# A three-layer graph attention kernel: where the final power of two enters Y of groups 5 to 7, and the order of the first block of layers 1 and 2

**Profiler page.** How to read it: one execution, slowest core, us unless ns; L and a number is a source line. 1 busy time by engine, 2 the same in 40 slices (tenths; PEclk the granted TensorE clock), 3 DMA queues, 4 the chain that set the end, 5 groups by cost and what they waited for, 6 DMA issues and landing times.

```text
span 692.0 us, 16459 instructions
## 1 busy us (share of the span) xinstructions
PE 593.0 (86%) x6515; PEld 564.9 (82%) x6515; DVE 600.1 (87%) x1372; ACT 513.0 (74%) x925; POOL 74.8 (11%) x79
## 2 busy tenths in 40 slices
PE   3647689978888778979999999979889999999975
PEld 2537678868788667869999999968879999999974
DVE  6899899999999987899789999988898877887672
ACT  4578899969889897648676788788666668566850
POOL 5000010121311211020011112110010000000000
PEclk9998999999999998999999999999989999999998
DMA  8984698869797400000000000000010000000000
GB/s 320 349 346 178 242 377 339 309 224 353 282 340 266 178 2 17 2 16 17 18 16 2 17 17 17 2 17 2 1 32 2 24 25 24 8 20 24 9 1 17
DMA packets 16200, 76.96 MB, mean 111 GB/s; under 512 B 3002, under 2 KB 4346, under 8 KB 7930
## 3 DMA queue, kind: packets, MB, share of 16 engines
q1 hardware_dynamic: 11776, 69.34, 26.3%
q10 hardware_dynamic: 4346, 6.56, 3.2%
HBM read 74.79 MB, written 1.10 MB: 110 GB/s over the span
## 4 chain that ended last, share of the span: by engine, by line
PE 52%; DVE 24%; ACT 11%; issue 7%; POOL 3%; DMA 3%; DVEq 0%; ACTq 0%; POOLq 0%
PE ps L511 47%; ACT signs L746 9%; DVE room L1312 3%; PE ps L468 3%; DVE room L1292 2%; POOL small L631 2%; DMA U<-u_rows_dram 2%; DVE S L1202 2%; DVE oddbits L935 1%; DVE mask L935 1%; DVE hn L1250 1%; DVE yf L1023 1%; DVE yf L1029 1%; PE ps L454 1%; DVE num L1216 1%
## 5 line engine op out<-in xcount | busy, mean ns | idle before, releaser
L746 ACT ACTIVATE signs<-U,vc 128x512 int8<-128x512 f32 x672 | 421.3, 710 | 15.6 <-DMA U<-u_rows_dram 6.9
L511 PE MATMUL ps<-Y,room 128*128 128x195 bf16 x4096 | 371.8, 250 | 58.3 <-DVE room L1292 30.1
L511 PEld LDWEIGHTS ps<-Y,room 128*128 128x128 fp8e4 x4096 | 354.5, 98 | 71.1 <-issue 54.5
L1312 DVE SCALAR_TENSOR_TENSOR room<-mask,signs 128x512 uint32<-128x512 uint32 x182 | 128.7, 707 | 34.3 <-issue 21.8
L1292 DVE SCALAR_TENSOR_TENSOR room<-mask,room 128x512 uint32<-128x512 uint32 x182 | 127.6, 701 | 1.0
L511 PE MATMUL ps<-room 128*128 128x195 bf16 x1024 | 95.5, 252 | 9.5 <-DVE room L1292 4.0
L511 PEld LDWEIGHTS ps<-room 128*128 128x128 fp8e4 x1024 | 89.7, 99 | 12.3 <-issue 6.0
L511 PE MATMUL ps<-Yodd,room 128*128 128x195 bf16 x1024 | 90.2, 247 | 2.0 <-DVE room L1292 2.0
L511 PEld LDWEIGHTS ps<-Yodd,room 128*128 128x128 fp8e4 x1024 | 87.4, 97 | 2.8 <-DVE room L1292 2.5
L1202 DVE TENSOR_REDUCE S<-ps 128x260 f32<-128x780 f32 (+1 forms) x54 | 44.9, 873 | 21.0 <-PE ps L511 20.7
L1141 DVE TENSOR_SCALAR signs<-U,nvc 128x512 uint8<-128x512 f32 x96 | 47.4, 494 | 0.0
(11 more groups left out here) (133 smaller groups left out, 402.9 us busy)
## 6 DMA issues: line engine op xcount, KB each, us to landing
room<-adj_dram SPq DMA_DIRECT2D x64, 1024.0 KB, 7.0
U<-u_rows_dram ACTq DMA_DIRECT2D x24, 256.0 KB, 3.2
X<-x_dram SPq DMA_DIRECT2D x4, 256.0 KB, 4.0
out_dram<-X SPq DMA_DIRECT2D x7, 128.0 KB, 3.0
out_dram<-X SPq DMA_DIRECT2D x2, 64.0 KB, 2.1
rhs<-mlp_w_dram ACTq DMA_DIRECT2D x2, 48.0 KB, 4.4
rhs<-w_dram SPq DMA_DIRECT2D x2, 48.0 KB, 4.4
signs<-wT_dram ACTq DMA_DIRECT2D x1, 48.0 KB, 3.4
```

The costliest lines, as they stand in the source:

```text
L511: last = pe.matmul(bank(u, i)[:, k * PARTS * E1:(k + 1) * PARTS * E1], weights(s, which, jj, i), yhat(layer, j, k), start=(j == 0 and k == ...
L746: last = act.activation(s8[:, jj * BW:(jj + 1) * BW], urow(layer, pair, u), ACT.Sign, bias=vc[:, layer % 2, j:j + 1])
L1312: dve.scalar_tensor_tensor(out=slot(s, 0), in0=edges(pair, g), scalar=bit, in1=signs[:, g % TSLOTS, :], op0=ALU.bitwise_and, op1=ALU.bitwi ...
```

**Old kernel.**

| | before |
|---|---|
| median of 3 runs (lowest to highest) | 697.22 us (695.57 to 697.66) |
| the profiled execution, its time / its span | 693.92 us / 692.0 us |
| mean granted TensorE clock | 0.977 |
| PE (matmul) busy | 593.0 us, 86% |
| DVE (VectorE) busy | 600.1 us, 87% |
| ACT (ScalarE) busy | 513.0 us, 74% |
| POOL (GpSimd) busy | 74.8 us, 11% |
| share of the chain that ended last: PE / DVE / ACT / issue | 52% / 24% / 11% / 7% |

**Reference program.**

```python
def attention_layer(h, adj, W, ...):          # called three times
    Wh = h @ W
    e = leaky_relu(u + v.T + c, slope)        # u, v: one number for each node, from Wh
    att = softmax(where(adj > 0, e, -big), axis=1)
    return att @ Wh
...
h = relu(layernorm(x)); x = x + attention_layer(h, ...) + bias
h = relu(layernorm(x))
for i in range(2):
    g = 0.2 * h0 + 0.8 * elu(attention_layer(g, ...))
x = x + concat([h0, g1, g2]) @ mlp_w + mlp_b
```

**Modification.** In layers 1 and 2 the exponents of groups 5 to 7 come from the final maximum and no longer from the maximum over these groups, so their Y is read as built and has no rescale. The first block makes the masks of group 7 after the last remainder of Y, and the row exponents after all masks; the second rescales of groups 2 and 3 are made behind groups 0 and 1 of block 1. The remainder of group 5 follows the scaling of the sums, ScalarE splits the signs of group 6, the row of U for block 1 is fetched at the end of the layer before, the wait for the row factors stands one step later, and the store of U and the exponential of the row exponents move into block 1. Left out below are the hunks that only narrow tiles by a column and rename the column of the near factor.

```diff
@@ -584,10 +584,10 @@
                                     pe.wait_ge(x_added, shares(layer - 1, *LAST, 1))
                                 pe.wait_ge(sum_ready, layer + 1)
                                 pe.matmul(bank(1, 2)[:, 0:C], hwide[:, :], rhs[:, layer, 0:C], start=True, stop=True).then_inc(mean_psum, 1)
-                            if layer:
+                            if layer and g < EARLY:
                                 pe.wait_ge(y_ready, y_scaled(layer, g))
                             else:
-                                pe.wait_ge(y_built, g + 1)
+                                pe.wait_ge(y_built, layer * NG + g + 1)
                         pe.wait_ge(pos_ready, G + 1)
                         pe.sem_inc(pe_passed, 1)
                         if layer and first and u and g < NEAR:
...
@@ -824,16 +824,18 @@
                     high(0, 1)
                 else:
                     exps(layer, EARLY, EARLY, NG)
-                    group_signs(0, 0, TURN_SIGNS, layer)
+                    group_signs(0, 0, TURN_SIGNS, layer, (0, 1))
                     high(layer, EARLY)
                     high(layer, EARLY + 1)
-                    mid(layer, EARLY)
                     act.wait_ge(factor_ready, layer)
                     act.wait_ge(bits_used, unit(layer, 0, 0, NEAR - 1) + 1)
                     for k in range(2):
                         sums_k = ps[:, 0, 2:4, k * PARTS * E1:(k + 1) * PARTS * E1]
-                        last = act.activation(sums_k, sums_k, ACT.Identity, scale=factor[:, k, QC:QC + 1].bitcast(F32))
+                        last = act.activation(sums_k, sums_k, ACT.Identity, scale=factor[:, k, EARLY:EARLY + 1].bitcast(F32))
                     last.then_inc(near_scaled, 1)
+                    group_signs(0, 0, TURN_SIGNS, layer, (2,))
+                    mid(layer, EARLY)
+                    group_signs(0, 0, TURN_SIGNS, layer, (3,))
                     mid(layer, EARLY + 1)
                     group_signs(0, 0, TURN_SIGNS + 1, layer)
                     high(layer, EARLY + 2)
...
@@ -857,18 +859,18 @@
                                 high(0, g + 1)
                         if b:
                             group_signs(pair, u, g, layer)
-                        if b == 0 and g == (0 if layer else 3):
+                        if (b, g) == ((1, 3) if layer else (0, 3)):
                             act.wait_ge(exps_in, layer + 1)
                             act.activation(ac[:, :, :], ac[:, :, :], ACT.Exp).then_inc(ac_ready, 1)
                         if layer == 0 and b and i < NB * NG and by_act(i):
                             convert(i)
-                        if b == 0 and layer and g == 7:
+                        if b == 1 and layer and g == 2:
                             store_u(layer, 1)
                         if layer < 2 and b == NB - 1 and g == 4:
                             store_u(layer + 1, 0)
                         if layer < 2 and b == NB - 1 and g == 7:
                             fetch(at + 1)
-                        if b < NB - 1 and g == (6 if b == 0 else ACT_FETCH_AT):
+                        if b < NB - 1 and (b or not layer) and g == (6 if b == 0 else ACT_FETCH_AT):
                             fetch(at + 1)
                         if layer < 2 and b >= 2 and g == EXP_AT and b - 2 < EARLY:
                             exps(layer + 1, b - 2, b - 2, b - 1)
...
@@ -895,6 +897,8 @@
                             group_signs(0, 0, g, layer + 1)
 
                 if layer < 2:
+                    act.wait_ge(act_signs, unit(layer, *LAST, NG - 1) + 1)
+                    fetch((layer + 1) * NB + 1)
                     act.wait_ge(u_in[(layer + 1) * NB % URING], 16 * ((layer + 1) * NB // URING + 1))
                 next_signs(0, 1)
                 turn_out(layer, NB // 2 - 1, 0)
...
@@ -1006,7 +1010,7 @@
             def q_of(layer, col, m0, m1):
 
                 alpha = ALPHA[layer]
-                dve.wait_ge(vu_ready, m1 if layer == 0 else epi(layer - 1, *LAST, 1) + 1 if m1 == NG else epi(layer - 1, 0, 0) + m1)
+                dve.wait_ge(vu_ready, m1 if layer == 0 else epi(layer - 1, 0, 0) + m1)
                 link(dve.reduce_max(vmax[:, :], vu[:, m0 * GT:m1 * GT, 0], AX.X))
                 dve.tensor_scalar(q[:, 0, col:col + 1], vmax[:, :], 1.0 / LN2, MAGIC, ALU.mult, ALU.add)
                 link(dve.tensor_scalar(q[:, 1, col:col + 1], vmax[:, :], alpha / LN2, MAGIC, ALU.mult, ALU.add))
...
@@ -1113,12 +1117,12 @@
                 product(layer, EARLY)
                 product(layer, EARLY + 1)
                 rescale(layer, NEAR)
-                rest(layer, EARLY)
                 dve.wait_ge(bits_used, unit(layer, 0, 0, NEAR - 1) + 1)
                 for k in range(2):
                     sums_k = ps[:, 0, 0:2, k * PARTS * E1:(k + 1) * PARTS * E1]
-                    last = dve.tensor_scalar(sums_k, sums_k, factor[:, k, QC:QC + 1].bitcast(F32), None, ALU.mult)
+                    last = dve.tensor_scalar(sums_k, sums_k, factor[:, k, EARLY:EARLY + 1].bitcast(F32), None, ALU.mult)
                 last.then_inc(near_scaled, 1)
+                rest(layer, EARLY)
 
             signs_base = 0
             for layer in range(LAYERS):
...
@@ -1126,8 +1130,6 @@
 
                 dve.wait_ge(vu_ready, epi(layer, 0, 0))
                 dve.reduce_max(top[:, :], vu[:, :, 0], AX.X).then_inc(part_max, 1)
-                if layer:
-                    q_of(layer, EARLY, EARLY, NG)
                 dve.wait_ge(part_max_row, layer + 1)
                 dve.reduce_max(vtop[:, :], bank(1, 0)[0:1, 0:P], AX.X).then_inc(top_ready, 1)
                 def own_signs(pair, u, g, layer=layer):
...
@@ -1149,13 +1151,12 @@
                 dve.wait_ge(top_spread, layer + 1)
                 dve.tensor_scalar(Q[:, 0:1], spread_bank(layer)[:, 0:1], 1.0 / LN2, MAGIC, ALU.mult, ALU.add)
                 link(dve.tensor_scalar(Q[:, 1:2], spread_bank(layer)[:, 0:1], alpha / LN2, MAGIC, ALU.mult, ALU.add))
+                link(dve.tensor_scalar(V[:, :], Q[:, :], MAGIC, LN2, ALU.subtract, ALU.mult))
+                dve.tensor_scalar(qln[:, :, EARLY if layer else 0], V[:, :], -1.0, SHIFT * LN2, ALU.mult, ALU.add).then_inc(q_ready, 1)
                 if layer:
-                    dve.tensor_scalar(V[:, :], Q[:, :], MAGIC, LN2, ALU.subtract, ALU.mult)
-                    factors(layer, Q, slice(0, QC + 1))
+                    factors(layer, Q, slice(0, EARLY + 1))
                     after_factors(layer)
                 else:
-                    link(dve.tensor_scalar(V[:, :], Q[:, :], MAGIC, LN2, ALU.subtract, ALU.mult))
-                    dve.tensor_scalar(qln[:, :, 0], V[:, :], -1.0, SHIFT * LN2, ALU.mult, ALU.add).then_inc(q_ready, 1)
                     convert_and_join(BY_TOP)
                     product(0, 0)
                     convert_and_join(BY_TOP + 1)
...
@@ -1197,12 +1198,12 @@
                             dve.wait_ge(half_used, layer + 1)
                         else:
                             dve.wait_ge(bits_used, unit(layer, pair, u, NG - 1) + 1)
-                        dve.wait_ge(ac_ready, layer + 1)
                         for k in range(2):
                             last = dve.tensor_reduce(
                                 S[:, t, k, :], ps[:, u, t, k * PARTS * E1:(k + 1) * PARTS * E1].rearrange("p t (q c) -> p t c q", q=PARTS),
                                 AX.X, ALU.add)
                     elif s == 1:
+                        dve.wait_ge(ac_ready, layer + 1)
                         ac4 = tiles(ac[:, :, :].rearrange("p k t -> p t k"), pair, u)[:, t, :]
                         last = dve.tensor_tensor(S[:, t, :, :], S[:, t, :, :], ac4.rearrange("p t (k o) -> p t k o", o=1).broadcast_to([P, nt, 2, E1]),
                                                  ALU.mult)
...
@@ -1312,34 +1313,29 @@
                         dve.scalar_tensor_tensor(out=slot(s, 0), in0=edges(pair, g), scalar=bit, in1=signs[:, g % TSLOTS, :],
                                                  op0=ALU.bitwise_and, op1=ALU.bitwise_and).then_inc(neg_ready, 1)
 
-                    def first_of_layer(g):
-
-                        neg_of(g)
-                        positive(g)
-                        if g == EARLY:
-                            sum_of_h()
-                            rest(layer, EARLY + 1)
-                        rescale(layer, g)
-                        if g == EARLY:
-                            product(layer, EARLY + 2)
-                            row_exponents()
-                            take(layer - 1, *LAST, 1)
-                            rescale_again(layer, 0)
-                        if g == EARLY + 1:
-                            rest(layer, EARLY + 2)
-                            rescale_again(layer, 1)
-                            rescale_again(layer, 2)
-                            copy_u(layer, 1)
-                        if g == EARLY + 2:
-                            rescale_again(layer, 3)
```

(43 more changed lines are left out.)

**After the run.** New time over old: 0.9956, so close to no change.

| | before | changed |
|---|---|---|
| median of 13 runs (lowest to highest) | 697.22 us (695.31 to 698.75) | 694.51 us (691.78 to 696.32) |
| ratio, 95% interval | | 0.9956 (0.994 to 0.9972) |
| the profiled execution, its time / its span | 693.92 us / 692.0 us | 693.93 us / 692.1 us |
| DVE busy / PE busy | 600.1 us / 593.0 us | 595.8 us / 594.6 us |
| granted TensorE clock | 0.977 | 0.978 |

The kernel is 2.7 us faster by the medians, 3.1 us by the ratio. The two profiled executions are equally long, and must not be compared as a whole: in the changed one the maximum that ends layer 0 was taken at 295.20 us against 291.22 us, and that delay was there well inside layer 0: the same sum of a block (L1202) started at 225.79 us instead of 221.56 us. The change did not make it, since in a second profile of the changed kernel the maximum came at 291.72 us.

What follows compares the result with a forecast made beforehand. TensorE waits for VectorE, then for block 1's masks; 2.0 less 0.3 less 1.2 moves the mask 0.5 us, with 1.1 us slack 1.6 us a layer, 3.2 in two: 694.0 us, range 690.5 to 697.8.

Steps and rivals of the forecast that it cites:

- The bound: First block of layers 1 and 2: TensorE waits for VectorE; without group 7's wait, block 1's masks take over.
- The sum: TensorE starts block 1's group 2 at 521.4 instead of 523.0: 1.6 us a layer, 3.2 in two.
- Slack of block 1's group 2 before: Group 2's mask ended at 521.9, TensorE reached that group at 523.0: 1.1 us of slack.
- Passes removed: VectorE loses the rescales of groups 5 to 7, two passes each of 0.67 us a pair: 2.0 us.
- Later exponentials: The exponentials wait for the maximum over all rows, taking 0.3 us from the mask's gain.
- Wait for ScalarE's high part of group 7: VectorE must wait for it ahead of group 7's masks, taking 1.2 us from the mask's gain.
- The order: The two second rescales moved into block 1 still stand ahead of group 2's mask and give nothing.
- The fetch: Fetching U early takes away a wait that ended just as VectorE came free; no gain counted.
- Slow products: First block: 32 products after the 2.17 us pause took 4.52 us; pauses and slow products some 5 us.
- The other side: Pause of about 2 us moves to block 1, slow products follow; 1 us lost a layer, 699 us; slower 0.12.

**Why the time was forecast rightly, and which terms were off.**

**The main cause.** The kernel is faster because VectorE no longer makes the three rescale passes over Y of groups 5 to 7 in each of layers 1 and 2. With these passes put back, as multiplications by one, at their old places and in VectorE's old order, the kernel took 0.9998 of the time before; without them, in the same order, 0.9927. That is 0.7%, 4.9 us, for this part alone. In the new order the passes cost less: put back there, the kernel took 0.9988, against 0.9956 without them (0.3%, 2.2 us), as part of them then runs while VectorE would wait. The change as a whole brings 0.9956 (0.994 to 0.9972), and 0.9960 in a second comparison, less than the 0.9927, because without the passes its new order gives part of the gain back.

**The bound.** The prediction said that TensorE waits for VectorE in the first block of layers 1 and 2, and that without the passes block 1's masks take over. The trace shows both: the pauses before groups 4, 6 and 7 fell from 2.17, 1.22 and 2.11 us to 1.35, 0.71 and 0.69 us, and new ones of 2.08 and 1.48 us came before block 1's groups 0 and 2, ended by VectorE's masks.

**The sum.** The prediction's sum gave 1.6 us a layer, 3.2 us in two, and 694.0 us. Measured were 694.51 us, and in the traces 1.71 us in layer 1 and 2.04 us in layer 2, from the maximum over all rows to block 1's transposes. That the time came within 0.5 us of it is in part luck: the terms below were off in both directions, and single runs of the changed kernel lie between 691.78 and 696.32 us. The terms, in layer 2:
- Slack of block 1's group 2 before: forecast 1.1 us. Counted back from the transpose at 530.95 us by the 8.21 us that lie between in the changed kernel, TensorE reached that group at 522.74 us and the mask had ended at 521.86 us: 0.9 us.
- Passes removed: 2.0 us. The mask of that group came 1.30 us earlier, where 0.5 us was forecast after the two terms that follow.
- Later exponentials: forecast 0.3 us. The first step of groups 5 and 6's Y on VectorE starts 3.08 us behind the maximum instead of 2.87: 0.2 us.
- Wait for ScalarE's high part of group 7: forecast 1.2 us, measured 0.53 us. This is the term that was mis-sized. ScalarE's signs for that group, which stand ahead of the high part, ended at 507.74 us, as VectorE finished the masks of group 6.
- 2.0 less 0.2 less 0.5 is 1.3 us, what the mask gained. With the slack of 0.9 us, less 0.14 us from the mask's end to TensorE's start, that is the 2.04 us.

**The start of group 4.** The prediction had no term for it. It came 0.8 us earlier (6.52 us behind the maximum instead of 7.34), because VectorE scales the sums ahead of group 5's remainder, and ScalarE ahead of its mid part. It gave nothing of its own, since a later mask of VectorE sets the end.

**The order.** The prediction said that the two second rescales moved into block 1 give nothing, since they still stand ahead of group 2's mask, and its only price for the new order was the wait for group 7's high part. The order does lose: with VectorE's old order and no passes, group 2 of block 1 started 0.69 us earlier and the ratio was 0.9927. In the old order the row exponents and second rescales are done while VectorE would wait for that high part; in the new one it waits 0.53 us first and does them afterwards. So 0.53 of the 0.69 us is the wait. In a kernel that leaves the two late rescales out (and with them part of the computation) the mask of group 2 came 1.4 us earlier and six runs gave a ratio of 0.9907, but in the profiled one slow products filled the same time, so what this is worth in a layer is not shown.

**The fetch.** The prediction counted nothing for the early fetch of U. With the fetch alone put back in the first block the ratio was 0.9959, against 0.9956 with the change: the same.

**Slow products.** Both half-speed spells of the first block are gone in the changed profiles (clock 0.91 before, 1.00 after), 2.7 and 2.8 us of TensorE's busy time. The prediction set its gain against some 5 us of pauses and slow products; the rows of the kernel before have 5.5 us of pauses and 3.2 us of slow products in layer 2. Only the part of this that ends behind VectorE's mask is gain: before, pauses and slow products together brought TensorE to block 1's group 2 0.9 us later than the mask, and that is their share of the 2.0 us at most. With the passes put back in the new order one layer ran at a clock of 1.00 and the other at 0.91, and both took 38.4 to 38.5 us from the maximum to block 1's transposes; with the old order put back as well, the layer whose slow products came last, right ahead of block 1, took 39.54 us, and the one where they came a group earlier 38.50 us.

**The other side.** The prediction's case for a slower kernel, a pause of about 2 us in block 1 with slow products behind it and a loss of 1 us a layer, did not come. The new pause of 2.08 us is there, but in both profiles of the changed kernel no slow products followed it. They did follow it, in both layers, where the late rescales were left out.

**What to carry to other kernels.**

Follow the engine that is waited for past the wait you remove, to the next thing that it must deliver, and take the gain from there: here 5.5 us of pauses and 3.2 us of slow products in a layer held 1.7 to 2.0 us of gain. When an in-order engine has to wait for another, put work that is needed soon anyway ahead of that wait and not behind it. Where a part of the run that comes ahead of the change varies by 3.5 us between two profiles of one kernel, compare the profiles from a common event on.

**What the runs showed of the hardware.**

- The granted clock after a pause of about 2 us cannot be told from the pause's length. In the kernel before, products ran slowly behind pauses of 2.17 and 2.11 us (32 in 4.52 us, the granted clock 0.62 in that stretch, a mix of the two levels 1.2 and 2.4 GHz); in the changed kernel behind 2.08 us they ran at full speed in both layers of both profiles. In the kernel that leaves the late rescales out they were slow behind 2.07 us (granted clock 0.51 in the 2.8 us behind it); with VectorE's old order and the passes put back, behind 2.32 us they were slow in layer 1 (4.52 us) and fast in layer 2 (2.90 us). The Trainium skill, "TensorE: Matmul & The Clock Gate", Part 1, says that the number of slow matmuls at the start of one kernel differs from run to run. The last pair agrees in kind, though it is two layers of one execution and not two runs.
- A mask of VectorE took longer where GpSimd's low part of Y ran beside it, as these rows of the changed kernel show: 1.62 us instead of 0.68 us, and it ended 0.55 us behind GpSimd's instruction.

```profile
505.36 1.13 POOL L647 TENSOR_TENSOR Y<-yf,Y 128x520 bf16<-128x520 f32 x1 [1.44 <-ACT Y L767]
505.42 1.62 DVE L1313 SCALAR_TENSOR_TENSOR room<-mask,signs 128x512 uint32<-128x512 uint32 x1
...
508.91 0.68 DVE L1313 SCALAR_TENSOR_TENSOR room<-mask,signs 128x512 uint32<-128x512 uint32 x1
```

The Trainium skill, "SBUF — State Buffer", section "SBUF: two separate sides", says that a VectorE instruction with two SBUF inputs and a GpSimd instruction that reads SBUF hold a shared pair of ports one at a time, and that the later one waits. The row agrees: the mask has two such inputs and started 0.06 us behind GpSimd's.
